# Sorting layer 0's edges in six column groups with carried remainders, in a two-layer graph network with mixing and expert stages

## What was changed

The block count becomes 416, the least that 392 columns and 25 tiles with one padded block each at the end can need. Six groups replace the four. A group's placement yields only full blocks, `n` at most, and beside them one short column of leftovers for each tile; `unpack` joins these with what each tile carried from the groups before, emits a tile's leftovers as a block once they fill one, and carries the rest on. Where a group's blocks begin is now only known on the chip, so `unpack` reads it with a value load. The payload of a column has `GCOLS[g] + 25` values in place of `GBLK[g]`. KV, QUERY and MLP start at earlier slots and are paced more closely. The moments of the MLP's result are taken in two batches (16 and 9 tiles) and the final scaling of the first 16 tiles is put before the end of the MLP. Eight numbers of filler matmuls are lower.

```diff
+GCOLS = [72, 48, 56, 72, 72, 72]
 ECOLS = sum(GCOLS)
...
-EBLK = sum(GBLK)
-WIDE = max(GBLK)
+READY = [max(0, c - T + 1) for c in GCOL0]
+EBLK = blocks_for(P * ECOLS, T) // EB * EB
+QUEUE = EBLK + 32
+WIDE = max(GWIDE)
 FBLK0 = blocks_for(2 * N, X)
 FBLK1 = blocks_for(T * P, X)
 FAR = 1 << 20
@@ -284,16 +285,19 @@
...
 def group_of(block):
 
-    return max(g for g in range(len(GCOLS)) if GBLK0[g] <= block)
-
-
-KV, QUERY, MLP = (91, 4.2), (215, 4.4), (340, 4.0)
+    return max(g for g in range(len(GCOLS)) if READY[g] <= block)
+
+
+KV, QUERY, MLP = (80, 3.3), (169, 3.3), (270, 4.1)
 GATE = 2
+NORMED0 = (0, 16, T)
 SPIN = (3, 2, 0, 2)
-SPIN_TAIL = 24
-SPIN_SORT = (14, 16)
-RANK0 = [None, 0, -12, -16]
-PERM = (25, -18)
+SPIN_TAIL = 17
+SPIN_SORT = (6, 8)
+RANK0 = [None, -8, -15, -12, -12, -12]
+RANKS = (("rank_hot", 0), ("rank_scan", 2), ("rank_count", 5), ("rank_total", 8), ("rank_base", 11),
+         ("rank_shift", 13), ("rank_owner", 14), ("rank_pick", 15), ("rank_flags", 16), ("rank_split", 18))
...
-        first = GBLK0[g - 1] + RANK0[g]
-        for stage, slot in (("rank_hot", 0), ("rank_scan", 2), ("rank_count", 5), ("rank_total", 8), ("rank_base", 11),
-                            ("rank_shift", 13), ("rank_owner", 14), ("rank_pick", 15), ("rank_split", 18)):
+        first = READY[g - 1] + RANK0[g]
+        for stage, slot in RANKS[3 if g == 1 else 0:]:
             put(stage, g, first + slot)
         n = GCOLS[g] // PB
-        start, stop = first + PERM[0], GBLK0[g] + PERM[1]
...
-        put("shift", k, pace(MLP, T - 1) - 20 + 4 * k)
-    for i in range(0, T, 2):
-        put("last", i, min(pace(MLP, T - 1) + 15 + i // 2, EBLK))
+        put("shift", k, pace(QUERY, T - 1) + 14 + 4 * k)
+    half = NORMED0[1]
+    for i in range(0, half, 2):
+        put("last", i, pace(MLP, half - 1) + 17 + 2 * i)
+    for i in range(half, T, 2):
+        put("last", i, pace(MLP, T - 1) + 15 + (i - half) // 2)
     for t in range(T):
...
-    for k, slot in ((1, pace(QUERY, T - 1) + 10), (2, pace(MLP, T - 1) + 13)):
+    for k, slot in ((1, pace(QUERY, T - 1) + 10), (2, pace(MLP, half - 1) + 14), (3, pace(MLP, T - 1) + 13)):
...
+        at0 = 0
+        sel = low[:, 0:T * T].rearrange("p (i b) -> p i b", i=T)
+        chosen = low[:, T * T:3 * T * T].rearrange("p (v i b) -> p v i b", v=2, i=T)
+        fresh = low_int[:, 3 * T * T:3 * T * T + WIDE + T]
+        fresh_lane = low_int[:, 3 * T * T + WIDE + T:3 * T * T + 2 * (WIDE + T)]
...
+        idx = sb("idx", [P, QUEUE], I32)
+        rec = sb("rec", [P, QUEUE])
+        recw = sb("recw", [P, QUEUE])
+        recsrc = sb("recsrc", [P, QUEUE])
+        eowner = sb("eowner", [1, QUEUE], I32)
...
             def rank_base(g):
                 dve.wait_ge(s_totals, g + 1)
-                link(dve.tensor_scalar(full, total_of, float(P - 1), None, ALU.add))
                 whole = m.small_int[:, 0:T]
-                link(dve.tensor_copy(whole, full))
-                link(dve.tensor_scalar(whole, whole, 7, None, ALU.arith_shift_right))
-                link(dve.tensor_copy(size, whole))
+                link(dve.tensor_copy(whole, total_of))
+                dve.tensor_scalar(pos_int[:, 0:T], whole, 7, None, ALU.arith_shift_right)
+                link(dve.tensor_scalar(part_int[:, 0:T], whole, P - 1, None, ALU.bitwise_and))
+                dve.tensor_copy(left, part_int[:, 0:T])
+                link(dve.tensor_copy(size, pos_int[:, 0:T]))
                 link(dve.tensor_tensor_scan(end, size, size, 0.0, ALU.add, ALU.max))
+                dve.tensor_tensor(cmp[:, :], jnum[:, 0:1].to_broadcast([P, T]), end, ALU.is_ge)
                 link(dve.tensor_tensor(base, end, size, ALU.subtract))
-                link(dve.tensor_scalar(base, base, float(P), -1.0, ALU.mult, ALU.add))
+                dve.tensor_reduce(own2[:, :], cmp[:, :], AX.X, ALU.add)
+                link(dve.scalar_tensor_tensor(out=base, in0=base, scalar=float(P), in1=steps[:, :], op0=ALU.mult, op1=ALU.add))
                 link(dve.tensor_tensor(base, base, before, ALU.subtract))
-                dve.tensor_tensor(base_of(compare(g)), base, earlier_of, ALU.add)
-                link(dve.tensor_tensor(cmp[:, :, :], jnum[:, :].unsqueeze(2).to_broadcast([P, 2, T - 1]),
-                                       small[:, 5, 0:T - 1].unsqueeze(1).to_broadcast([P, 2, T - 1]), ALU.is_ge))
-                dve.tensor_reduce(own2[:, :], cmp[:, :, :], AX.X, ALU.add).then_inc(s_own, 1)
+                link(dve.scalar_tensor_tensor(out=base, in0=rest[:, :], scalar=float(P * P), in1=base, op0=ALU.mult, op1=ALU.add))
+                link(dve.tensor_tensor(base_of(compare(g)), base, earlier_of, ALU.add))
+                dve.tensor_scalar(diag[:, :], m.ident[:, :], own2[:, 0:1], None, ALU.mult).then_inc(s_own, 1)
+
+            def rank_flags(g):
+                end_group = g == len(GCOLS) - 1
+                dve.tensor_scalar(less, rest[:, :], jnum[:, 0:1], None, ALU.is_gt)
+                link(dve.tensor_tensor(held, rest[:, :], left, ALU.add))
+                dve.tensor_scalar(full, held, 0.5 if end_group else P - 0.5, None, ALU.is_ge)
+                link(dve.tensor_scalar(full2, held, P + 0.5, None, ALU.is_ge))
+                dve.tensor_tensor_scan(rank, full, full, 0.0, ALU.add, ALU.max)
+                link(dve.tensor_tensor_scan(rank2, full2, full2, 0.0, ALU.add, ALU.max))
+                dve.tensor_tensor(turn, rank, full, ALU.mult)
+                dve.tensor_tensor(turn2, rank2, full2, ALU.mult)
+                link(dve.tensor_tensor(ends[:, :], ends[:, :], end[:, T - 1:T], ALU.add))
+                dve.tensor_copy(ends_int[0:1, 2 * g + 1:2 * g + 2], ends[0:1, :])
+                dve.tensor_scalar(none, full, -1.0, 1.0, ALU.mult, ALU.add)
+                link(dve.scalar_tensor_tensor(out=rest[:, :], in0=full, scalar=-float(P), in1=held, op0=ALU.mult, op1=ALU.add))
+                link(dve.tensor_tensor(ends[:, :], ends[:, :], rank[:, T - 1:T], ALU.add))
+                link(dve.tensor_copy(ends_int[0:1, 2 * g + 2:2 * g + 3], ends[0:1, :]))
 
...
+                dve.tensor_tensor(table_of(compare(g))[:, 0:n], tile_row[:, 0:n], m.iota[:, 0:n], ALU.add)
+                link(dve.tensor_tensor(table_of(compare(g))[:, n:n + T], end, m.iota[:, 0:T], ALU.add))
...
+            def choose(what, ranks):
+                link(dve.tensor_tensor(sel, m.iota[:, 1:T + 1].unsqueeze(2).to_broadcast([P, T, T]),
+                                       ranks.unsqueeze(1).to_broadcast([P, T, T]), ALU.is_equal))
+                for v in range(2):
+                    ins = dve.tensor_tensor(chosen[:, v, :, :], what[:, v, :].unsqueeze(1).to_broadcast([P, T, T]), sel, ALU.mult)
+                link(ins)
+
+            def emit(at, top):
+                e = dve.value_load(ends_int[0:1, at:at + 1], min_val=0, max_val=top)
+                dve.tensor_reduce(rec[:, bass.ds(e, T)], chosen[:, 0, :, :], AX.X, ALU.add)
+                link(dve.tensor_reduce(recw[:, bass.ds(e, T)], chosen[:, 1, :, :], AX.X, ALU.add))
+
             def unpack(g):
-                nb, b0 = GBLK[g], GBLK0[g]
-                q = slice(b0, b0 + nb)
-                dve.wait_ge(s_placed, (GCOL0[g] + GCOLS[g]) // PB)
-                dve.tensor_copy(recw[:, q], perm[:, nb:2 * nb])
-                link(dve.tensor_copy(idx[:, q], perm[:, 0:nb]))
-                link(dve.tensor_scalar(rec_int[:, 0:nb], idx[:, q], 12, None, ALU.arith_shift_right))
-                dve.tensor_copy(recsrc[:, q], rec_int[:, 0:nb])
-                dve.tensor_scalar(idx[:, q], idx[:, q], 4095, None, ALU.bitwise_and).then_inc(s_rec, 1)
+                n, nb, top = GCOLS[g], GWIDE[g], GCOL0[g]
+                end_group = g == len(GCOLS) - 1
+                new = n + T if end_group else n + T
+                new = min(new + (T if end_group else 0), QUEUE - top)
+                both = lambda a: a.unsqueeze(1).to_broadcast([P, 2, T])
+                dve.wait_ge(s_placed, (GCOL0[g] + n) // PB)
+                e = dve.value_load(ends_int[0:1, 2 * g:2 * g + 1], min_val=0, max_val=top)
+                dve.tensor_copy(rec[:, bass.ds(e, n)], perm[:, 0:n])
+                dve.tensor_copy(recw[:, bass.ds(e, n)], perm[:, nb:nb + n])
+                link(dve.tensor_copy(brought[:, :, :], perm[:, 0:2 * nb].rearrange("p (v b) -> p v b", v=2)[:, :, n:nb]))
+                link(dve.tensor_tensor(over[:, :, :], brought[:, :, :], both(less), ALU.mult))
+                link(dve.tensor_tensor(kept[:, :, :], brought[:, :, :], over[:, :, :], ALU.subtract))
+                link(dve.tensor_tensor(kept[:, :, :], kept[:, :, :], carried[:, :, :], ALU.add))
+                choose(kept, turn)
+                emit(2 * g + 1, top + n)
+                if end_group:
+                    choose(over, turn2)
+                    emit(2 * g + 2, EBLK)
+                else:
+                    link(dve.tensor_tensor(carried[:, :, :], kept[:, :, :], both(none), ALU.mult))
```

(126 more changed lines are left out.)

72 lines of the change are left out of this document (39 added, 33 removed).

## What the kernel has to compute

```python
xn = _layernorm(x, axis=-1)
x = x + _L0_gnn_ref(xn, A, B, src, dst, edge_weight, bn_weight, bn_bias) + _L0_mix_ref(xn[None], ...)[0]

def _L0_gnn_ref(input, A, B, edge_row, edge_col, edge_w, bn_weight, bn_bias):
    ...
    vals = support[edge_col] * edge_w[:, None]
    output = jax.ops.segment_sum(vals, edge_row, num_segments=N)
    mean = jnp.mean(output, axis=0)
    var = jnp.mean(jnp.square(output - mean), axis=0)
    normed = (output - mean) * jax.lax.rsqrt(var + BN_EPS) * bn_weight + bn_bias
    return jnp.tanh(normed)
```

## The kernel as it stood

| what | us |
|---|---|
| median of 3 runs (lowest to highest) | 1775.69 (1774.57 to 1777.87) |
| the profiled execution, its own time | 1782.45 |
| its span in the trace | 1780.7 |
| first to last start of a gather of the block loop | 84.6 to 762.2 |
| busy in the span: TensorE (matmul), VectorE, ScalarE, GpSimd | 1608.9, 1031.0, 815.5, 742.9 |

### Profiler output for the unedited kernel

One profiled execution on the slowest core, in us unless ns is written; L12 is line 12 of the kernel. 1 busy time (PEld: TensorE's weight loads), 2 busy tenths in 40 slices (PEclk: granted clock), 3 DMA queues, 4 the chain that ended last, 5 costly groups with the idle time before them and its releaser, 6 DMA issues. The chain is left out here.

```text
span 1780.7 us, 29938 instructions
## 1 busy us (share of the span) xinstructions
PE 1608.9 (90%) x9271; PEld 1381.2 (78%) x9272; DVE 1031.0 (58%) x2279; ACT 815.5 (46%) x2466; POOL 742.9 (42%) x853
## 2 busy tenths in 40 slices
PE   3869889977888998998999999999789979998997
PEld 3847567755776777997899999999666669997886
DVE  6888886689888556857232223333168676624332
ACT  3329668845777775441322223322124446661110
POOL 1377766656767777710133333333200172001442
PEclk9969999988999999997999999999899989999999
DMA  5134623352336733426311111111077333233552
GB/s 157 49 100 107 104 86 90 89 81 78 100 91 189 198 107 98 93 24 199 110 32 35 34 34 35 35 35 35 14 216 182 108 70 123 104 120 136 178 173 91
DMA packets 98896, 175.49 MB, mean 99 GB/s; under 512 B 26166, under 2 KB 68101, under 8 KB 98529
## 3 DMA queue, kind: packets, MB, share of 16 engines
q0 software_dynamic: 36944, 105.34, 23.1%
q1 hardware_dynamic: 51994, 58.07, 10.1%
q10 hardware_dynamic: 9846, 10.70, 1.9%
HBM read 137.95 MB, written 38.03 MB: 99 GB/s over the span
## 5 line engine op out<-in xcount | busy, mean ns | idle before, releaser
L540 POOL DMA_INDIRECT g_rows<-support,g_idx x488 | 473.7, 971 | 212.1 <-issue 131.6
L1036 PE MATMUL banks<-g_rows,g_hot 128*128 128x256 f32 x976 | 293.2, 407 | 68.9 <-DVE g_acc L762 40.0
L1036 PEld LDWEIGHTS banks<-g_rows,g_hot 128*128 128x128 f32 x976 | 176.8, 199 | 133.4 <-issue 87.9
L762 DVE TENSOR_TENSOR g_acc<-g_acc,banks 128x256 f32 x488 | 204.2, 419 | 121.1 <-PE banks L1036 67.1
L1324 ACT ACTIVATE ex_hs<-banks,ex_b 128x128 f32<-128x128 f32 x448 | 121.6, 383 | 294.8 <-PE banks L1248 294.8
L1248 PEld LDWEIGHTS banks<-ex_xt,ex_w 128*128 128x128 f32 x1792 | 208.7, 192 | 4.5 <-issue 0.9
L1248 PE MATMUL banks<-ex_xt,ex_w 128*128 128x128 f32 x1792 | 209.3, 275 | 1.2 <-DVE ex_xt L1337 1.2
L1388 PE MATMUL banks<-ffn_w,ex_hs 128*128 x896 | 202.5, 379 | 0.0
L582 ACT ACTIVATE g_hot<-g_hot,g_recw 128x128 f32<-128x128 f32 x488 | 167.0, 392 | 76.6 <-DVE g_hot L756 76.6
L1388 PEld LDWEIGHTS banks<-ffn_w,ex_hs 128*128 128x128 f32 x896 | 166.0, 190 | 20.3
L988 PE MATMUL banks<-ffn_w 128*128 128x272 f32 (+1 forms) x640 | 176.9, 400 | 0.8 <-ACT ffn_w L593 0.8
(11 more groups left out here) (405 smaller groups left out, 2611.5 us busy)
## 6 DMA issues: line engine op xcount, KB each, us to landing
hidden<-ar_ht SPq DMA_DIRECT2D x25, 512.0 KB, 2.9
ffn_w<-in_f_w SPq DMA_DIRECT2D x8, 1024.0 KB
ffn_w<-in_f_w ACTq DMA_DIRECT2D x8, 1024.0 KB, 12.0
f_wd<-in_f_wd SPq DMA_DIRECT2D x8, 1024.0 KB, 7.8
g_rows<-support,g_idx POOLq DMA_INDIRECT x488, 2.8
cp_y<-results SPq DMA_DIRECT2D x10, 512.0 KB, 7.6
graph<-cp_gr SPq DMA_DIRECT2D x25, 130.0 KB, 2.9
support<-g_td SPq DMA_DIRECT2D x25, 128.0 KB, 1.7
```

The lines of the kernel that those rows point to most:

```text
L540: pool.indirect_dma_start(out=rows[j % RING][:, :], out_offset=None, in_=d.support, in_offset=bass.IndirectOffsetOnAxis(ap=idx[:, j:j + 1] ...
L762: dve.tensor_tensor(a, a, out_bank[j % 6].unsqueeze(1), ALU.add).then_inc(s_add, 1)
L1036: pe.matmul(out_bank[j % 6], hot[j // EB % 3][:, j % EB, :], rows[j % RING][:, :], start=True, stop=True).then_inc(s_sum, 1)
```

## Measured

The kernel needs nearly the same time, 0.42% less.

| what | before | after |
|---|---|---|
| median, us (runs) | 1781.3 (14) | 1772.66 (14) |
| ratio to before, 95% interval | | 0.9958 (0.9942 to 0.9975) |
| the profiled execution, own time / span | 1782.45 / 1780.7 | 1778.06 / 1776.3 |
| starts of the loop's gathers, first to last | 84.6 to 762.2 | 98.8 to 759.8 |
| gathers | 488 | 416 |

The kernel is faster by 0.4%, 7 to 8 us, where 63 us were forecast, and 68 in the loop alone. The median of before is higher than the one that stands ahead of the prediction, since it is of more runs.

A forecast was written before the change was run, and what follows sets the result against it. No engine alone was taken to bound layer 0's block loop before; VectorE would become the limit in the query stretch. 1775.7 - 68 (loop) + 8 (start) - 3 (fillers, normalisation) = 1713 us, range 1675 to 1750.

The forecast's parts named there:

- What was removed and added: Block loop: VectorE's work stays near 520 us, with 50 us added; TensorE's falls from 603 to 520 us.
- At VectorE 85% busy the loop lasts about 615 us: Whole block loop: at that VectorE share it takes 1.48 us a block, 68 us less than before.
- The unpack as a chain: In the loop: each unpack is a chain that holds back the adds; no separate size was given.
- VectorE and not TensorE as the limit: Query stretch of the loop: VectorE becomes the limit, its work near 520 us while TensorE's falls to 520.
- The start: Before the first gather: the new sort steps and the longer unpack cost about 8 us.
- Fillers and the earlier half of the last normalisation: Fewer fillers and the earlier first half of the last normalisation give back 3 us.
- The way to slower: Loop: chained unpacks and packed stages stall both engines, 1.65 us a block, 1790 us in all; slower: chance 0.05.

## Review

### Why the prediction missed: the loop was sized by VectorE's share over the whole of it

Predicted were 1713 us, 1675 to 1750; measured 1772.7, where the kernel before took 1781.3. The direction held; the gain was forecast at 63 us and was 7 to 8, outside the range.

**Main cause.** The gain of 72 fewer blocks was eaten by the VectorE steps that the change adds for leftovers. With those steps left out (joining, selecting and carrying leftovers, the flags that say which tile has filled a block, three extra steps of the split), the same kernel of 416 blocks in six groups took 1722.3 us, 0.9667 of the kernel before (0.9638 to 0.9695); with them it takes 1772.7 us, 0.9958 (0.9942 to 0.9975). The 2.9% between them, 52 us, stands beside 50.7 us of VectorE's busy time. By part it was 12.3 us at the start and 50.0 us in the part of the loop with the sort, for 41.0 us less of VectorE's work there; the last part lost 9.0 us, where the gathers of blocks without their leftovers, one row 128 times, landed later (6.2 us in place of 3.0 in the median). That the two totals, 52 and 50.7, are nearly equal is thus in part luck. The converse holds too: 22.1 us of such passes added to the kernel before made it slower by 1.17%, 21 us.

**What was removed and added: right for VectorE, 16 us too much for TensorE.** The prediction said that VectorE's work in the loop would stay near 520 us, 50 us added and 56 removed, and that TensorE's would fall from 603 to 520. The traces show 523.7 us before and 521.9 after for VectorE, 596.0 and 529.2 for TensorE. The placing matmuls gave 46 us where 40 were estimated, but the block matmuls 35 us and not 43, as each took 416 ns in place of 407 at a lower granted clock in the loop (a mean of 0.90 against 0.94), and TensorE's other work took some 14 us more.

**The step that failed: "At VectorE 85% busy the loop lasts about 615 us".** It lasts 661.9 us, at a share of 79%. No row gave 85% for a whole loop: over the loop before it was 77% (523.8 of 683 us), and the 89.8% that the prediction had came from one busy stretch of 100 us. One mean was put on parts with different limits. While the sort goes on VectorE's work sets the time of the changed kernel, at a share of 83.0% (81.5% before, where TensorE was the busier in some stretches, 69.0 of 69.0 us in one); in the last 112 blocks the gathers do, at 1.28 us each, and there VectorE is busy for 64% of the time (65% before). Summed by part after the fact, 430 us of work at the 81.5% of before and 112 blocks at 1.28 us make 671 us, at the measured 83% 661. That VectorE's work moved was what to see: the blocks it lost were spread over the loop, but what it gained fell into the sorting part, now 304 blocks in place of 352, where it went from 408.8 to 430.1 us.

**The unpack as a chain: right in kind, too small.** The prediction named it as what holds back the adds, and put the whole loop's rate at 1.48 us a block; it is 1.59. Each unpack, some twenty operations, most of them in a chain, occupies VectorE for 8 us with nothing for the blocks between, and stands behind the next group's scan of 3.9 us. The gathers of every group now wait for it, 73.5 us in all where it was 7.2. With the leftover steps out of it the sorting part fell by 35.2 us. But this wait isn't the cause by itself: with the ranks moved behind the unpack it fell to 63.1 us and the kernel became slower by 0.65%, as the waits for row buffers grew (90.7 to 114.8 us).

**VectorE and not TensorE as the limit: right.** The prediction had VectorE become the limit as TensorE's work falls. With the placing matmuls of groups 1 to 5 at half their width, 23 us less of TensorE's work in the sorting part, that part took 514.6 us in place of 518.0, and the kernel was only 0.3% faster than the changed one.

**The start: +8 foreseen, +14.2 measured** (84.6 to 98.8 us). The leftover steps are 6.4 us of it and the flags and split steps another 5.9, by the first gather in the runs without them (92.4 and 86.5 us). Both stand ahead of the first group's placing or gathers; the prediction had put 8 us on the two without working them out.

**Fillers and the earlier half of the last normalisation: -3 foreseen.** What follows the last gather is 2 us shorter. With all eight filler counts put back TensorE was busy for 28.9 us more and the kernel took 0.995 of before against 0.9958, a difference that can't be told from none.

**The way to slower** (1.65 us a block, 1790 us) lay nearer to the truth than the forecast: 1.59 was measured. It had the stalls of `unpack` in it; the lower clock where fillers went, its other part, cost nothing that could be told.

**What stays open.** Even without the added steps the loop took 620.9 us, 101 us over 416 gathers at 1.25 us, where the kernel before was 69 us over (and the changed kernel 142). Of the 101 us 9 lie in the last part, where the missing leftovers made the gathers land later. That the same KV, query and sort work now falls on fewer blocks, and can't hide behind gathers that are no longer there, would explain the rest; it was not shown, and how much each stage has of this was not tried, nor were the two-batch moments put back alone. Nor was TensorE's clock in the sorting part separated from the rest: it was 0.93 before, 0.87 after and 0.92 without the added steps, so some of the 50.0 us may have come by way of it, though 23 us less of TensorE's work gave only 3.4.

### What to carry to other kernels

Divide a loop by what limits each part before pricing a change: fewer iterations give their full time back only where the iteration itself was the limit, here the last 112 blocks. Where another engine's side work sets the pace, price each us of the added steps at about one us of time, however small they are: here 52 for 50.7 in all and 50.0 for 41.0 in the sorting part of the changed kernel, and 21 for 22.1 in the kernel before. And where a wait that shows in the profile is only moved by another order, look whether the busy time of the limiting engine changed; if not, expect no gain from it (here 10 us less of one wait came with a kernel 12 us slower). A run that leaves work out can slow another part: look at each part before taking its whole time as the price.

### What the runs showed of the hardware

The steps of the flags handle 1 to 25 elements and take 0.14 to 0.43 us each in the trace, where an add over 256 elements takes 0.42: fourteen of them, 2.4 us. The Trainium skill says in "Perfetto Trace Analysis", section "Optimizing Scalar/DVE Operations", that each VectorE instruction pays an overhead for data access and that grouping work into larger operations can help where the engine is saturated. These durations agree with the overhead; no run here grouped the steps.

TensorE's granted clock (1 is its level of 2.4 GHz, 0.5 that of 1.2) had a mean of 0.93 in the sorting part before, 0.87 after and 0.92 with the added steps left out, where TensorE was busy for 86%, 76% and 82% of the time; with the fillers after the loop put back the mean clock rose from 0.924 to 0.942 and the time did not change by an amount that can be told.

Indirect gathers back to back started 1.25 us apart, 0.95 us of it on GpSimd and 0.30 us to the next. A gather landed after 2.8 us in the median of the whole loop. In the last part of the loop it was 3.0 us, and 6.2 and 6.7 us in the two runs where blocks of zero indices read one row 128 times.
